# h of a mixture-of-experts kernel turned by VectorE and sixteen DMAs instead of by TensorE, the second matrix two blocks behind

## What was changed

Blocks 2 to 30 no longer use `transpose_h`. VectorE transposes the 32x32 squares of h (`turn_blocks`); SyncE then moves the quarters between partition groups with sixteen DMAs of 32 rows of 1 KB, from SBUF to SBUF (`send`); ScalarE copies what arrived into the PSUM banks that TensorE wrote before, and into the high part (`take_in`); VectorE subtracts as before. The contraction of block s is done in step s+2, both halves together. The scatter comes three steps behind instead of one. The buffers lie in `x`, so VectorE first waits until its stores have landed. SyncE issues only the first six weight pieces; the others are loaded by GpSimd with an indirect DMA right behind the split of the piece before (`load_behind`). Blocks 0, 1, 31 and the two behind 31 are turned by TensorE as before.

```diff
+            def send(s, par, n):
+                sp.wait_ge(h_turned, s * 2 - (2 * FIRST_SENT - 2))
+                sp.wait_ge(hT_hi, s * 2 - 2)
+                for a in range(QUARTERS):
+                    for q in range(QUARTERS):
+                        sp.dma_start(arrived[par][q * QUAD:(q + 1) * QUAD, a * QW:(a + 1) * QW],
+                                     turned[par][a * QUAD:(a + 1) * QUAD, q * QW:(q + 1) * QW]).then_inc(h_in[par], 16)
...
+            def load_behind(e, p):      # GpSimd, after split_low(e, p)
...
+                nc.gpsimd.indirect_dma_start(out=wraw[:, p * PIECE:(p + 1) * PIECE], out_offset=None, in_=table,
+                                             in_offset=bass.IndirectOffsetOnAxis(ap=w_row[:, p:p + 1], axis=0))\
+                  .then_inc(w_behind[p], 16)
...
+            def take_in(s, par, n):     # ScalarE
+                act.wait_ge(h_in[par], (n + 1) * ARRIVALS)
+                by_chunk = arrived[par].rearrange("p (a j c) -> p j a c", a=QUARTERS, j=2 * JH)
+                whole = lambda ap: ap.rearrange("p (j a c) -> p j a c", j=JH, a=QUARTERS)
+                for jh in range(2):
+                    act.wait_ge(hT_split, s * 2 + (jh - 1))
+                    nc.scalar.activation(whole(bank[4 + jh][:, :]), by_chunk[:, jh * JH:(jh + 1) * JH, :, :], ACT.Copy)\
+                      .then_inc(hT_made, 1)
+                for jh in range(2):
+                    act.wait_ge(half_summed if jh == 0 else y_made, s)
+                    nc.scalar.activation(whole(hT[:, jh, 0, :]), by_chunk[:, jh * JH:(jh + 1) * JH, :, :], ACT.Copy)\
+                      .then_inc(hT_hi, 1)
...
+            def sent_step(s, par, n=None):   # ScalarE
+                if n is not None:
+                    take_in(s - 2, par, n)
+                gate(s, 0)
...
+                x_high(s + 1, 1 - par)
+                stage(s + 2, par)
+                middle_piece(s)
+                gate(s, 1)
+                end_pieces(s)
...
+            def sent_step(s, par, read_last=False):   # TensorE
                 e = expert_of(s)
                 expand(s, par, 0, e)
...
+                transpose_x(s + 1)
+                expand(s, par, 1, e)
...
+                if not isinstance(s, int) or s >= FIRST_SENT + 2:
+                    e_before = expert_of(s - 2)
+                    contract(s - 2, 0, e_before)
+                    contract(s - 2, 1, e_before)
...
+            def turn_blocks(s, par, hf, n):  # VectorE
+                dve.wait_ge(h_made, 2 * s + hf + 1)
+                if hf == 0 and (not isinstance(n, int) or n >= 1):
+                    dve.wait_ge(h_in[par], n * ARRIVALS)
+                out = turned[par].rearrange("p (q j c) -> p j q c", q=QUARTERS, c=QUAD)[:, hf * JH:(hf + 1) * JH, :, :]
+                V.transpose(out, h[:, hf, :].rearrange("p (j q r) -> p j q r", j=JH, q=QUARTERS)).then_inc(h_turned, 1)
...
+            def sent_step(s, par, n):        # VectorE
+                if not isinstance(s, int) or s >= FIRST_SENT + 2:
+                    weigh(s - 3)
+                    h_low(s - 2, 0)
+                    h_low(s - 2, 1)
+                product(s, 0)
...
+                x_low(s + 1, 1 - par)
+                if n is not None:
+                    turn_blocks(s, par, 0, n)
+                product(s, 1)
+                if n is not None:
+                    turn_blocks(s, par, 1, n)
```

More of the change, by code:

```diff
@@ L44 @@
 FULL = 2 * T // P
-PAIRS = (FULL - LEAD) // 2
+PAIRS = (FULL - LEAD) // 2 - 2
 HALF = I // 2
@@ L51 @@
 CODES = 8 * (E - 2) + 7
+FIRST_SENT, LAST_SENT = LEAD, FULL - 2
+QUARTERS = 4
+QW = I // QUARTERS
+ARRIVALS = 16 * QUARTERS * QUARTERS
 PIECE = GU // 2
@@ L90, in _const_columns @@
                     ("first", E), ("alone", E), ("second", E), ("place", P), ("begin", BEGINS), ("token", NT),
-                    ("filler", 1)):
+                    ("filler", 1), ("w_row", 3), ("w_row_step", 3), ("w_row_last", 3)):
         CONSTS[name] = (at, at + n)
@@ L173, in build_program @@
         token_at = sb("token_at", [P, SLOTS], I32)
+        w_row = sb("w_row", [P, 3], I32)
         index_in = sb("index_in", [P, RING], I32)
@@ L231, in build_program @@
         at_place = [ap.rearrange("p (i n) -> p i n", i=PICKS) for ap in places]
+        spent = x[:, :, :].rearrange("p t n -> p (t n)")
+        turned = [spent[:, I * q:I * (1 + q)] for q in range(2)]
+        arrived = [spent[:, I * (2 + q):I * (3 + q)] for q in range(2)]
+        assert 4 * I <= NT * XW
         misc = ctx.enter_context(nc.psum_tensor("misc", [P, 512], F32))
@@ L297, in build_program @@
             sem(n) for n in ("gu_made", "silu_made", "h_made", "hT_made", "hT_hi", "hT_split", "y_made", "y_out"))
+        w_behind = [sem(f"w_behind{p}") for p in range(3)]
+        w_row_ready = sem("w_row_ready")
+        h_turned, half_summed = sem("h_turned"), sem("half_summed")
+        h_in = [sem(f"h_in{q}") for q in range(2)]
         block = ctx.enter_context(nc.Block(no_gpsimd_drain=True))
@@ L389, in _ @@
             sp.wait_ge(x_loaded[0], 32)
-            for q in range(5, 3 * E):
-                load_piece(q)
+            load_piece(5)
+            def send(s, par, n):
[5 more added lines that the diff above has]
+                                     turned[par][a * QUAD:(a + 1) * QUAD, q * QW:(q + 1) * QW]).then_inc(h_in[par], 16)
+            for s in range(FIRST_SENT, LAST_SENT + 1):
+                send(s, s % 2, (s - FIRST_SENT) // 2)
             sp.wait_ge(out_init, 16 * B)
@@ L410, in _ @@
             pool.wait_ge(fills, 8)
+            def load_behind(e, p):
+                pool.sem_inc(index_settled, 1)
+                nc.gpsimd.tensor_scalar(w_row[:, p:p + 1], w_row[:, p:p + 1], c("w_row_step")[:, p:p + 1],
+                                        c("w_row_last")[:, p:p + 1], ALU.add, ALU.min).then_inc(w_row_ready, 1)
+                pool.wait_ge(w_row_ready, 3 * e + (p + 1))
+                table = (gu_d.rearrange("e p (h n) -> (e p h) n", h=PIECES_GU) if p < 2
+                         else dn_d.rearrange("e p n -> (e p) n"))
+                pool.sem_inc(index_settled, 1)
+                nc.gpsimd.indirect_dma_start(out=wraw[:, p * PIECE:(p + 1) * PIECE], out_offset=None, in_=table,
+                                             in_offset=bass.IndirectOffsetOnAxis(ap=w_row[:, p:p + 1], axis=0))\
+                  .then_inc(w_behind[p], 16)
             def split_low(e, p):
@@ L417, in split_low @@
                                         piece_of(where, 0, p), ALU.subtract).then_inc(w_lo, 1)
+                pool.wait_ge(w_lo, 3 * e + (p + 1))
+                load_behind(e, p)
             def split_low_first(p, a=0, z=PIECE // CHUNK):
@@ L523, in _ @@
             pool.wait_ge(masks_in, 16)
+            nc.gpsimd.tensor_copy(w_row[:, :], c("w_row")).then_inc(w_row_ready, 3)
             split_low_first(0)
@@ L573, in middle_piece, with behind @@
                 v = pool.value_load(tab[0:1, 1, bass.ds(s, 1)], min_val=0, max_val=CODES)
-                with pool.If(v > 0):
+                with pool.If((v & 2) > 0):
                     split_low((v >> 3) + 1, 1)
             def end_pieces(s):
+                v = pool.value_load(tab[0:1, 1, bass.ds(s, 1)], min_val=0, max_val=CODES)
+                with pool.If(v > 0):
+                    split_low((v >> 3) + 1, 2)
                 v = pool.value_load(tab[0:1, 2, bass.ds(s, 1)], min_val=0, max_val=CODES)
                 with pool.If(v > 0):
-                    for p in range(3):
-                        with pool.If((v & (1 << p)) > 0):
-                            split_low((v >> 3) + 1, p)
+                    split_low((v >> 3) + 1, 0)
+                    with pool.If((v & 2) > 0):
+                        split_low((v >> 3) + 1, 1)
+            def behind(s):
+                return () if s < 3 else (3,) if s < FULL else (3, 2) if s == FULL else (2, 1) if s == FULL + 1 else (1,)
             def step(s, r, lead=False):
@@ L588, in step @@
                 here, ahead = (r + 1) % RING, (r + 2) % RING
-                scatter(s - 1, r, index_out[:, r:r + 1])
+                for back in (behind(s) if isinstance(s, int) else (3,)):
+                    q = (r + 1 - back) % RING
+                    scatter(s - back, q, index_out[:, q:q + 1])
                 if isinstance(s, int) and s + 4 > FULL + 1:
@@ L635, in finish @@
                 pool.wait_ge(index_kept, s * 2 + 5)
-                scatter(s, s % RING, index_out[:, s % RING:s % RING + 1])
+                for n in range(s - (2 if s < FULL else 1 if s == FULL else 0), s + 1):
+                    scatter(n, n % RING, index_out[:, n % RING:n % RING + 1])
             def rest(s):
@@ L648, in _ @@
             pool.wait_ge(y_added, 16 * (last + 1))
+            for p in range(3):
+                pool.wait_ge(w_behind[p], 16 * (E - 1))
             pool.sem_inc(all_landed, 1)
@@ L667, in split_high @@
             def split_high(e, p):
```

(146 more changed lines are left out.)

## What the kernel has to compute

```python
x = hidden_states.reshape(-1, H)
probs = softmax(x @ gate_w.T)
w, idx = top_k(probs, 2); w = w / sum(w)
combine[t, idx] += w
for e in range(8):                       # gup [2048, 256], dn [256, 1024]
    g, u = split(x @ gup.T, 2)
    acc = acc + combine[:, e:e+1] * (silu(g) * u @ dn.T)
out = x + tanh(g_ffn) * acc
```

## Baseline

| | before |
|---|---|
| profiled execution: time / span | 430.82 us / 428.8 us |
| granted TensorE clock, mean | 0.981 |
| busy PE / PEld / DVE / ACT / POOL | 398.6 / 335.3 / 213.2 / 207.0 / 251.3 us |
| the same from 260 to 300 us | 40.00 / 35.24 / 17.08 / 19.19 / 25.81 us, clock 1.00 |
| DMA share, GB/s from 260 to 300 us | 0.35, 89 |
| PE in all of 140 to 380 us | 240.00 of 240 us |
| PE from 410 to 429 us | 10.04 of 19 us |
| ScalarE copy of 128x512 (hT from PSUM) | 592 ns |
| VectorE subtraction of 128x512 (low part of hT) | 684 ns |
| GpSimd split of a 128x2048 piece | 4.6 us |
| matmuls of the transposes of h, x272 | 40.8 us busy, 272 ns each |

### Profiler output for the unedited kernel

The page is one execution under the profiler, slowest core; times in us unless marked ns, Lnnn a source line. Parts: engine busy times, 40 slices in busy tenths (PEclk is TensorE's granted clock), DMA queues, the critical chain, the costliest instruction groups (busy, mean ns, idle before and its releaser), DMA issues.

```text
span 428.8 us, 10531 instructions
## 1 busy us (share of the span) xinstructions
PE 398.6 (93%) x2483; PEld 335.3 (78%) x2484; DVE 213.2 (50%) x582; ACT 207.0 (48%) x452; POOL 251.3 (59%) x247
## 2 busy tenths in 40 slices
PE   6977779789899999999999999999999999999982
PEld 6644447467688888888888888888888888888872
DVE  2555898799353344444433543443344434434441
ACT  1559786546633364256327523573336435723220
POOL 3105678694596459539935963399326953992113
PEclk9998998899899999999999999999999999999998
DMA  8970016404346316414441551145411731122112
GB/s 272 401 304 25 26 53 225 152 21 128 136 134 212 50 26 203 141 25 108 155 130 25 191 152 25 25 122 166 106 25 25 221 123 26 24 33 33 14 15 32
DMA packets 19439, 46.19 MB, mean 108 GB/s; under 512 B 2304, under 2 KB 13696, under 8 KB 16320
## 3 DMA queue, kind: packets, MB, share of 16 engines
q1 hardware_dynamic: 11632, 35.18, 23.7%
q0 software_dynamic: 6528, 9.09, 12.0%
q10 hardware_dynamic: 1248, 1.57, 1.0%
HBM read 37.10 MB, written 9.00 MB: 108 GB/s over the span
## 4 chain that ended last, share of the span: by engine, by line
PE 72%; POOL 5%; DMA 4%; issue 2%; ACT 1%; DVE 1%; POOLq 0%; DVEq 0%
PE att L1084 21%; PE sc L1062 21%; PE qbank L1062 10%; PE misc L1062 10%; PE pT L1072 6%; DMA rows_scratch<-x 3%; POOL dn L491 2%; PE att L1008 2%; ACT gu L682 1%; DMA out<-xT_all,index_out 1%; POOL dn L422 1%; DMA xT_all<-rows_scratch,index_in 1%; POOL xT_all L509 1%; POOL route L469 0%; POOL out L567 0%
## 5 line engine op out<-in xcount | busy, mean ns | idle before, releaser
L567 POOL DMA_INDIRECT out<-xT_all,index_out x34 | 54.6, 1605 | 110.5 <-DVE xT_all L1378 101.3
L1084 PE MATMUL att<-dn,hT 128*128 x816 | 113.7, 289 | 1.5 <-DVE xT_all L1378 1.5
L1084 PEld LDWEIGHTS att<-dn,hT 128*128 128x128 f32 x816 | 101.5, 190 | 1.7 <-issue 1.7
L1062 PE MATMUL sc<-gu,xT 128*128 x408 | 102.1, 399 | 0.0
L1062 PEld LDWEIGHTS sc<-gu,xT 128*128 128x128 f32 x408 | 74.2, 188 | 14.7
L1062 PE MATMUL misc<-gu,xT 128*128 x204 | 81.2, 398 | 2.3 <-DVE xT L1348 1.1
L1062 PE MATMUL qbank<-gu,xT 128*128 x204 | 81.0, 397 | 0.0
L416 POOL TENSOR_TENSOR gu<-wraw,gu 128x2048 f32 (+1 forms) x14 | 64.5, 4623 | 1.6 <-issue 1.5
L1355 DVE TENSOR_TENSOR xT_all<-xT_all,sc 128x512 f32<-128x512 f32 x34 | 23.4, 688 | 84.1 <-ACT xT_all L766 84.1
L766 ACT ACTIVATE xT_all<-misc 128x512 f32<-128x512 f32 x34 | 20.3, 597 | 71.2 <-PE qbank L1062 71.2
L1355 DVE TENSOR_TENSOR xT_all<-xT_all,qbank 128x512 f32<-128x512 f32 x34 | 23.4, 687 | 58.8 <-ACT xT_all L766 58.8
(11 more groups left out here) (202 smaller groups left out, 470.4 us busy)
## 6 DMA issues: line engine op xcount, KB each, us to landing
wraw<-in_gu SPq DMA_DIRECT2D x16, 1024.0 KB, 5.6
wraw<-in_dn SPq DMA_DIRECT2D x8, 1024.0 KB, 5.1
x<-in_x SPq DMA_DIRECT2D x8, 266.0 KB, 12.4
xT_all<-in_xT SPq DMA_DIRECT2D x4, 512.0 KB, 12.1
out<-x SPq DMA_DIRECT2D x8, 256.0 KB, 2.9
rows_scratch<-x SPq DMA_DIRECT2D x3, 532.0 KB, 3.6
out<-xT_all,index_out POOLq DMA_INDIRECT x34, 3.9
rows_scratch<-x SPq DMA_DIRECT2D x2, 266.0 KB, 4.4
```

Of the source, the lines that this page charges most:

```text
L567: nc.gpsimd.indirect_dma_start(out=out_d, out_offset=bass.IndirectOffsetOnAxis(ap=index, axis=0), in_=y[:, r, :], in_offset=None, compute_ ...
L1062: mm = nc.tensor.matmul(bank[2 * hf + n][:, :], xT[:, par, xp, k, :], gu_part(where, wp, k * 2 * I + col, HALF), start=(k == 0 and xp == 0 ...
L1084: mm = nc.tensor.matmul(bank[6][:, 0:D], hT[:, hf, hp, j * P:(j + 1) * P], dn_part(where, wp, (hf * JH + j) * D, D), start=(hf == 0 and j ...
```

## Forecast, written ahead of the run

TensorE was taken to set the pace from block 2 to the end. 433.3 - 32 for transposes + 7 (5 for collisions, 2 for start and end) gave 408, leaned to 406 us, range 398 to 424.

## Timing with the edit

New time over old: 1.0855, so slower.

The changed kernel takes 469.17 us (median of 4 runs, 466.96 to 471.12) against 432.64 us for the kernel before on the same chip: ratio 1.0855, 95% interval 1.0825 to 1.0886. It is 8.6% slower. The profiled execution took 469.71 us with a span of 467.9 us.

The account below looks back on a forecast made before the run.

Parts of the forecast that it names:

- the transposes cost TensorE 1.1 us per block, all of it on the path: Block 2 to the end: two groups of four transposes of h, 0.55 us each, leave TensorE, which sets the pace.
- the 32 us forecast for 29 blocks: Saving on TensorE from the removed transposes: 29 blocks at 1.10 us each, 32 us, all on the path.
- the additional copies and turns fit on ScalarE and VectorE: Per block, two 0.59 us copies on ScalarE and two turns near 0.68 us on VectorE fit into 8.38 us.
- sixteen issues take 5.3 to 6 us: SyncE's sixteen DMA issues per block, at a median of 0.33 us each, take about 5.3 to 6 us.
- The rival that the forecast named as the strongest: Small DMA issues cost 0.6 us, SyncE needs about 10 us per block, kernel 448 us; slower by over 0.5% had 0.13.
- the way round fits into two blocks: From first product's second half through DMAs, copies and subtraction: some 13 to 14 us, against two blocks, 16.8 us.
- colliding transfers cost about 5 us: 21 weight pieces sharing the DMA engines could each exceed the 3 us slack by 0 to 1 us; 5 us taken back.

## Review

### Why the prediction was wrong

The forecast was 406 us (398 to 424) and the measured time is 469.17 us; it went the other way.

**The main cause.** The change took 1.1 us of transposes per block from TensorE and put in their place work that two other instruction streams cannot do in the time of a block. SyncE issues sixteen DMAs, one after another, at 0.635 us each, 10.2 us per block against TensorE's 8.4 to 8.5. Close under it lies GpSimd, which now also loads the weights: with no DMAs sent it needs 10.4 us per block of an expert with four blocks and 9.5 us of one with five (41.7 and 47.3 us from the first split of an expert to that of the next; a split is GpSimd's subtraction for the low part of a 1 MB weight piece, 4.6 us each). Against the 469.2 us of the changed kernel, either relieved alone gains little or nothing: eight DMAs for sixteen, with the same rows and bytes, gave 462.3 us, four of the sixteen issued by ScalarE 462.7 us, no DMAs at all 455.2 us, and the loads given back to SyncE 474.8 us. Eight DMAs and the loads with SyncE together gave 416.6 us, against 431.5 us for the kernel before. So neither is the cause alone, and gains of 46 us (from 462.3) and 58 us (from 474.8) appear only when both are gone. With fewer than sixteen DMAs the quarters of h are not exchanged, so these times are no gain that could be had; they show where the time goes.

**That the transposes cost TensorE 1.1 us per block, all of it on the path: nearly held.** With no DMAs sent and the loads back on SyncE a block takes 8.5 us late in the kernel against 9.48 us before. For the whole kernel the 32 us forecast for 29 blocks were too much: this run gained 20 us (411.1 against 431.5). At 1.0 us a block 29 would be left; about 4 us of them lie ahead of the first product of the sorted blocks, which started at 91.0 us and not at 87.2, and 3 us in more idle time of TensorE from 100 to 180 us.

**That the additional copies and turns fit on ScalarE and VectorE: held.** A turn of 128x512 took 706 ns, where 0.7 us was assumed. In the run with neither DMAs nor GpSimd's loads VectorE was busy for 145.2 and ScalarE for 150.1 of the 240 us from 140 to 380 us, with TensorE busy for 236.4.

**That sixteen issues take 5.3 to 6 us: the step that failed first.** The 0.33 us were the median of issues of 1 MB weight pieces that SyncE made one at a time, mostly after a long wait. Back to back and for 32 KB from SBUF to SBUF the median was 0.59 us, and 0.04 us between two. It does not come from the rows: 64 rows took 0.597 us. The start of the kernel before already had issues that follow one another, and they were dearer than 0.33 us (start us, us for the issues of a row):

```profile
2.38 1.10 SPq L336 DMA_DIRECT2D x<-in_x  x2
3.53 0.58 SPq L332 DMA_DIRECT2D xT_all<-in_xT  x1
```

The rival that the forecast named as the strongest was exactly this, 0.6 us an issue. It put the kernel at 448 us, with 10 us per block, and all slower outcomes together had a chance of 13%. From the start of the first send to the end of the last the changed kernel took 306 us (123.2 to 429.3 us), 10.55 us per block, where 29 blocks of the kernel before take 275 us at 9.48; that is 31 of the 39 us between the spans. The other 8 us lie in the start and in the work behind the last send, and no run separates them.

**That the way round fits into two blocks.** The forecast added up 13 to 14 us from the first product to the landed and copied h, against 16.8 us. With 10.2 us for the issues in place of 6 the same sum gives 17 to 18 us, an estimate, which no longer fits. With eight DMAs per block and SyncE's loads TensorE was busy for 232.97 of 240 us, so there it fitted nearly everywhere.

**What the sum left out: the second limit.** The forecast spoke of the 1 MB pieces only as traffic on the DMA engines and did not price the move of their issue to GpSimd. A load puts 2.7 us between two splits that ran on without a gap before, and 4.0 us between the last split and the scatter, where 0.2 us were. Part of it seems not to be the work itself: before, the scatter started 0.2 us behind a split, as if its preparation had run beside it, and with a wait for the split's own semaphore in between it no longer does. That is read from the traces; the wait was not tried alone. With the sends left out and these loads kept the kernel took 455.2 us, with the loads on SyncE 411.1 us: 44 us for this move. Three superfluous loads, issued near the end of the kernel, went with it; at 9.1 us of GpSimd for the three loads of an expert, an estimate from the traces, they are at most a fifth of it.

**That colliding transfers cost about 5 us: about that size.** With the loads on SyncE, eight DMAs per block with the same 512 KB made the kernel 5.6 us slower than none (416.6 against 411.1 us). That is the traffic and the way round together; which of them it is, was not separated, nor what it is with sixteen.

The Trainium skill, "DMA: Bandwidth & Descriptors", section "Issuing engines are not separate DMA queues", says that spreading DMAs over several engines saves only the sequencer's time to start them, which it calls usually small beside the DMA. The first half agrees with the run in which ScalarE issued four of the sixteen: the issues kept their 0.59 us on SyncE and took 0.617 us on ScalarE. As for the second, the issuing of 32 KB pieces was not small here: it was 55% of the chain that ended last.

### What to carry to other kernels

Before work goes from a full engine to "idle" ones, add up each receiving instruction stream per step of the loop, the issues of DMAs and the waits on its own semaphores too, and not only its busy time: in the busy shares of the changed kernel GpSimd stood at 60% of the span and SyncE was not listed, and yet both needed longer than the 8.4 us that a block has on TensorE. Take the price of an issue from issues that follow one another and have the same size and direction as the new ones. If taking away one suspect changes little, look at what leads the chain in that run before giving up the suspect: two limits that lie a few per cent apart hide each other's cost, and only a run without both shows it.

### What the runs showed of the hardware

An issue on SyncE's queue costs the same for 32 and for 64 rows of 1 KB (0.591 and 0.597 us), about 1.8 times the 0.328 us of a lone 1 MB load. It is not small pieces alone that are dear: with sixteen sends and the 1 MB loads on the same queue, the loads right behind the sends took mostly 0.43 to 0.53 us each. With twelve of the sixteen on SyncE and four on ScalarE the issues took 0.592 and 0.617 us, so two queues issuing side by side did not slow each other.

Idle time on TensorE also took the clock along. In the changed kernel it waited 4.74 us up to 141.29 us; the granted clock was 1.00 before that wait and 0.50 from 141.3 to 147 us, and 0.87 over the 40 us of the window. Timeline of TensorE and windows:

```profile
141.29 5.49 PE L1175 MATMUL att<-dn,hT 128*128 x24 [4.74 <-DVE hT L1493]
...
152.72 3.03 PE L1175 MATMUL att<-dn,hT 128*128 x24
```

```profile
140.00:180.00 40.00, 34.40 (x176) 30.04 (x177) 20.19 (x42) 20.43 (x37) 27.73 (x26) 0.87 0.57 153
180.00:220.00 40.00, 34.70 (x186) 28.59 (x185) 19.31 (x41) 21.61 (x39) 27.10 (x25) 0.99 0.52 141
```

The 24 matmuls behind that wait took 5.49 us, the same ones at the full clock 3.03 us: they ran at the lower level (1.2 GHz, not 2.4). Over the span the mean clock was 0.949 against 0.981 before, and 0.982 once both limits were relieved. So "busy" TensorE time in a kernel that waits contains slow time, and part of the loss is hidden there: TensorE was busy for 397.1 us after and 398.6 us before, with 232 matmuls less. How much of that is the clock was not separated.
